# Dense bf16 products ahead of the experts' norm and ahead of the latent weight products

### What is the reference?

```python
x = x + _L0_ffn_ref(_layernorm(x, axis=-1), gate_w, expert_bias, ...)   # in it: gate_logits = flat_x @ gate_w + expert_bias
...
q_hk = (hidden_q @ Wq.T).reshape(Bv, Sv, H, K)
q_big = jnp.einsum('bshk,hkq->bshq', q_hk, w_kc_q)
...
q_r = jnp.einsum('bshq,hqr->bhsr', q_big, W_qr)
k_r = jnp.einsum('bld,hdr->bhlr', kv_r, W_kr)
scores = jnp.einsum('bhsr,bhlr->bhsl', q_r, k_r)
...
ctx_lat = jnp.einsum('bhsd,hkd->bhsk', ctx_c, w_kc_kv)
return ctx_lat.transpose(0, 2, 1, 3).reshape(Bv, Sv, H * K) @ Wo.T
```

### Which lines change?

A helper issues `n` bf16 products of the identity with itself (128 rows, 512 columns each), every one into the same PSUM bank, with no semaphore; nothing reads that bank before it is written anew. 36 of them stand at the head of TensorE's program in the experts' norm (bank 5), and 20 at the head of its program in the latent stage's first block (bank 0).

```diff
+def busy_products(pe, c, b, n):
+
+    out = bank(c, b).rearrange("p (a n) -> p a n", n=P)
+    for _ in range(n):
+        pe.matmul(out, c.ident_b[:], repeated(c.ident_b[:], 4), start=True, stop=True)
...
+            if gate:
+                busy_products(pe, c, 5, 36)
             staggered(pe, NT, [(0, transpose)] + ([(1, logits)] if gate else []) + beside_t(pe), peel=NT if beside else 2)
...
+            busy_products(pe, c, 0, 20)
             for h in range(NH2):
                 wait(pe, qkl_ready, h - 1)
```

### Where does the old version spend its time?

The page is one execution under the profiler, slowest core; times in us unless marked ns, Lnnn a source line. Parts: engine busy times, 40 slices in busy tenths (PEclk is TensorE's granted clock), DMA queues, the critical chain, the costliest instruction groups (busy, mean ns, idle before and its releaser), DMA issues. The chain is left out here.

```text
span 3794.0 us, 62184 instructions
## 1 busy us (share of the span) xinstructions
PE 3216.1 (85%) x17378; PEld 2004.7 (53%) x17378; DVE 2807.8 (74%) x4744; ACT 1577.3 (42%) x2750; POOL 1781.7 (47%) x1188
## 2 busy tenths in 40 slices
PE   2479975699899527669999999978999999978999
PEld 1168842588576414236565665644555555544444
DVE  5779966799777565278878797964877888885555
ACT  3567736677344212124343443433444444432111
POOL 1289942899501035254425253333666666651221
PEclk9689987899899558879999999977999999998999
DMA  3100011000100244220100002020000000000001
GB/s 125 45 1 1 0 45 45 1 0 0 56 22 15 106 150 132 64 82 1 39 0 31 8 0 68 17 52 20 12 11 11 11 11 11 6 20 25 25 25 44
DMA packets 74094, 126.67 MB, mean 33 GB/s; under 512 B 26878, under 2 KB 36590, under 8 KB 71186
## 3 DMA queue, kind: packets, MB, share of 16 engines
q1 hardware_dynamic: 68466, 116.92, 9.0%
q0 software_dynamic: 3920, 8.44, 1.1%
q10 hardware_dynamic: 1616, 0.16, 0.0%
HBM read 100.67 MB, written 20.64 MB: 32 GB/s over the span
## 5 line engine op out<-in xcount | busy, mean ns | idle before, releaser
L739 DVE TENSOR_TENSOR_SCAN X<-wq_in,pair 128x1024 f32<-128x1024 f32 x256 | 562.4, 2265 | 49.7 <-ACT wq_in L704 24.5
L781 POOL TENSOR_TENSOR X<-X,cbc 128x1024 f32<-128x1024 f32 x256 | 539.8, 2135 | 22.9 <-DVE X L739 20.1
L833 PE MATMUL pair<-X,ident_f 128*128 128x256 f32 x2048 | 486.8, 381 | 14.4 <-POOL X L781 14.4
L833 PEld LDWEIGHTS pair<-X,ident_f 128*128 128x128 f32 x2048 | 371.3, 191 | 64.9 <-POOL X L781 19.9
L704 ACT ACTIVATE wq_in<-dt,A 128x508 f32 (+1 forms) x512 | 325.3, 707 | 131.8 <-DVE X L739 131.6
L1092 PE MATMUL pair<-arena 128*128 128x512 bf16 (+1 forms) x960 | 364.8, 380 | 6.6 <-DVE arena L1995 2.3
L1093 PE MATMUL pair<-arena 128*128 128x512 bf16 (+1 forms) x960 | 364.6, 380 | 0.0
L1094 PE MATMUL pair<-arena 128*128 128x512 bf16 (+1 forms) x960 | 364.5, 380 | 0.0
L1913 POOL TENSOR_TENSOR arena<-arena,minus_half 128x5 f32<-128x5 f32 x64 | 103.2, 1613 | 482.8 <-DVE arena L2034 482.8
L2415 POOL TENSOR_TENSOR arena<-arena 128x512 f32<-128x512 f32 x192 | 241.6, 1272 | 152.8 <-DVE arena L2441 152.8
L1092 PE MATMUL pair<-arena,zh 128*128 (+2 forms) x768 | 268.1, 349 | 25.7 <-POOL arena L1787 23.4
(11 more groups left out here) (394 smaller groups left out, 7474.3 us busy)
## 6 DMA issues: line engine op xcount, KB each, us to landing
arena<-in_w_qkv SPq DMA_DIRECT2D x4, 2560.0 KB, 9.0
ff_wf<-in_ff_w SPq DMA_DIRECT2D x11, 768.0 KB, 4.2
cbc<-c_rows SPq DMA_DIRECT2D x8, 1024.0 KB, 7.7
ex_wf<-in_ex_w SPq DMA_DIRECT2D x8, 1024.0 KB, 5.8
arena<-in_w_latent SPq DMA_DIRECT2D x16, 512.0 KB, 3.5
ex_kept<-kept_counts SPq DMA_DIRECT2D x7, 1024.0 KB, 7.9
expert_sums<-moe_zeros SPq DMA_DIRECT2D x1, 4864.0 KB, 14.7
w_in_f<-in_w_in SPq DMA_DIRECT2D x1, 4096.0 KB, 13.5
```

The lines of the kernel that those rows point to most:

```text
L739: dve.tensor_tensor_scan(hst[:, k % RING, :], a, PR[k % 2][:], 0.0, ALU.mult, ALU.add).then_inc(h_ready, 1)
L781: g.tensor_tensor(hst[:, k % RING, :], hst[:, k % RING, :], cbc[:, nq, b0 * SN * P:(b0 + 2) * SN * P], ALU.mult).then_inc(hc_ready, 1)
L833: ins = pe.matmul(out, c.ident_f[:], src[:, :, n, :], start=False, stop=(nq == NST // SN - 1 and p == 1 and n == SN - 1))
```

### What were the times without the change?

| what | value |
|---|---|
| median of 3 runs (lowest to highest) | 3795.46 us (3794.69 to 3796.62) |
| the profiled execution's own time | 3796.0 us, span 3794.0 us |
| mean granted TensorE clock | 0.913 |
| TensorE, VectorE busy | 3216.1 us (85%), 2807.8 us (74%) |
| experts' norm: last product before it | 1243.45 to 1244.47 us |
| experts' norm: VectorE's first instruction, TensorE's first transpose | 1248.22 us, 1261.90 us |
| experts' norm: granted clock in each 5 us from 1250 to 1310 us | 0.50 |
| experts' norm: TensorE busy in each 5 us from 1270 to 1300 us | 5.00 us |
| latent, first block: TensorE's first product, last transpose's end | 2538.47 us, 2597.38 us |
| latent, first block: granted clock in each 5 us from 2535 to 2595 us | 0.50 |
| bf16 128x512 product, start to start, at 0.50 and at 1.00 | 0.43 us, 0.22 us |
| cross attention ahead of the experts, 1230 to 1240 us: granted clock | 1.00 |

### What was expected?

TensorE at the lower clock was taken to set the pace at both places. With 18 to 19 us less in the latent block and 0 in the norm, the forecast was 3777 us, range 3763 to 3785; faster 0.88.

### What happened to the run time?

Change in run time: -0.48%.

The kernel takes 3776.39 us (median of 5 runs, 3774.51 to 3781.88) in place of 3795.46: ratio 0.9952, 95% interval 0.9941 to 0.9964. The medians differ by 19.1 us; the interval of the ratio allows 14 to 22 us. The profiled execution took 3777.46 us, its span is 3775.5 us, and the mean granted clock rose from 0.913 to 0.921.

What follows compares the result with a forecast made beforehand.

Steps and rivals of the forecast that it cites:

- The latent block's 20 products cost about 7.5 us on the path: Latent block: twenty products at 0.43 us are at most 8.6 us; taken as 7.5 us, all on the path.
- A head takes 1.9 us at 1.00, with TensorE still the bound: Latent block: a head falls from about 3.5 to 1.9 us, above the roughly 1.1 us ScalarE or VectorE needs.
- The latent block's float32 work holds the clock: Latent block: the clock stays up, as in the float32 cross attention; if not, 8 us are merely added, 3803 us.
- The block lasts about 40 us, 18 to 19 us less: Latent block: sixteen heads 30.4 us, four transpose groups about 2 us, products 7.5 us; about 40 us against 58.9 us.
- The norm's products cost nothing and gain nothing: Experts' norm: 36 products, about 11 us, cost nothing since TensorE is idle until 1261.90 us; expected gain 0.
- The clock falls in the wait ahead of the third tile, and up to 12 us more would go if it held: Experts' norm: the store wait grows to over 3 us, the clock falls, fourteen tiles stay at 2.45 us; otherwise 12 us more.

### Why was the prediction right, and where one step missed?

**The main cause.** Twenty dense bf16 products lift TensorE's clock from 0.50 to 1.00 ahead of the latent weight products, where TensorE alone sets the pace, and the block's own work keeps it there. A head, one of the block's 16 rounds of float32 products, falls from 3.58 to 1.92 us; the block falls from 58.9 to 39.6 us although it starts its useful work 7.1 us later. With only these products the kernel took 3775.3 us, as fast as with the whole change (3776.4); with only those in the norm it took 3794.8 us, as before (3795.5 to 3795.8). With a similar delay, 6.1 us, filled by the stage's own 64-row float32 products the clock stayed at 0.50 for thirteen heads and the kernel took 3794.1 us (one run). So it is neither the delay nor the mere presence of TensorE work; what other work than dense bf16 products would do was not tried.

Point by point:

- *The latent block's 20 products cost about 7.5 us on the path.* Right: 7.13 us. The clock rose some 5.5 us after the first of them. The Trainium skill, "TensorE: Matmul & The Clock Gate", section "Wait — 56ns, not 53.3ns?", gives 426.7 and 215.7 ns from start to start for 512-column products at the two levels; this case's traces agree, with 0.43 and 0.22 us for the bf16 ones.
- *A head takes 1.9 us at 1.00, with TensorE still the bound.* Right: 1.92 us, and TensorE was busy for 32.55 of the 32.60 us behind the products. That the sum is so close is partly luck. The estimate for the six small instructions (0.95 us) was a little high, 0.86 us. The large pair was taken a little low, 0.96 against 1.06 us, since it was read where transposes follow, which holds for the last four heads only; for the same reason a head at 0.50 was put at 3.5 and not at 3.58 us. At 1.00 the two errors cancel. VectorE needs 1.25 us for a head (0.56 and 0.69 us) and not roughly 1.1, as ScalarE does (0.49 and 0.60 us); both stay below TensorE's 1.92.
- *The latent block's float32 work holds the clock.* Right: 1.00 until the end of the block. This had only been inferred from the cross attention ahead of the experts, which ran at 1.00 with float32 products of the large pair's shape (128 rows, 512 columns), but has none of the 64-row ones.
- *The block lasts about 40 us, 18 to 19 us less.* Right but for a little: 39.6 us, 19.3 us less. The predicted 3777 us stands against 3776.39 measured.
- *The norm's products cost nothing and gain nothing.* Right: the norm lasted 56.42 us against 56.43.
- *The clock falls in the wait ahead of the third tile, and up to 12 us more would go if it held.* This step missed, so the forecast of no gain came out right for a reason that was wrong in part. The wait did grow to over 3 us (3.30 us), but the clock fell ahead of it, at 1266 us, while the second tile's logits were still running: the 36 products ended at 1260.68 us and TensorE had then waited 3.17 us for the first tile. And the wait was not the only obstacle. With dense products put into both idle stretches, ahead of the first and of the third tile, the clock stayed up through them, fell at 1271 us all the same after the third and fourth tile, and the norm shrank by 1.7 us, not by 12. In place of the step stands: the norm's transposes and seven-column products lost the higher clock even when TensorE had no longer wait than 0.51 us. Why they lost it and the latent products kept it was not taken apart, and the part of that short wait stays open. Float32 transposes and narrow products don't lose it everywhere: the cross attention ahead of the experts, with 512-column products between its transposes and 32-column ones, held 1.00 from 1180 to 1245 us in the kernel before.

### What carries over to other kernels?

Where one engine sets the pace of a stretch at TensorE's lower clock, products whose result nobody reads can pay for themselves: here 7.1 us of them bought 26 us (58.9 to 32.5 us), because the work that followed without a barrier kept the clock it was given. Before adding them, look for two things in the trace: that the clock is at 0.50 through the stretch while TensorE is busy throughout, and that work like it holds 1.00 elsewhere. The first sign alone is not enough: the norm showed it too, with TensorE busy for all of 1270 to 1300 us at 0.50. There the 36 products gained nothing, and with its two long waits filled the norm lost the clock after two more tiles and gained 1.7 of 56.4 us.

### What did the runs show of the hardware?

In the latent block the same work kept the clock up but didn't raise it for 44 us. Before the change TensorE was busy for 44.00 of the 44 us from 2540 to 2584 us in the latent block, at 0.50 throughout; after it, the same products held 1.00 for 32.6 us. Here the level at which the stretch started decided how it went on; in the norm it did not, as the work there started at 1.00 and lost it (at 1266 us; at 1271 us with the long waits filled).

Where the block started at 0.50, the clock rose only once groups of transposes stood between the heads: within 2595 to 2596 us in the kernel before, behind the third group, and within 2590 to 2591 us, right behind the first group, in the run with the stage's own float32 products ahead in place of the bf16 ones. The Trainium skill, "TensorE: Matmul & The Clock Gate", section "Part 4: PE-mode transpose", says that the higher clock doesn't engage for transposes. Where the clock was up, the block's transposes ran at it: a group of four took 0.53 us in place of 0.99, start to start. No run here had transposes alone take the clock up, and whether it was they that tipped it is open.

The Trainium skill, "TensorE: Matmul & The Clock Gate", section "Why this matters for your kernels", advises to leave no long idle stretches between bursts of matmuls, so that the clock stays up. In the norm with its two long waits filled the clock fell with no wait longer than 0.51 us behind the products: here the measurement decides, and leaving no long wait was not enough for this work.
